# A memset behind every indirect DMA of a routed feed-forward kernel, with the wait moved from the next DMA to the next memset

### Which function is being tuned?

```python
# x: (16, 512, 512); fside = u = v: (16, 1, 512, 16); cond: (16, 512)
def cond_ref(x, u, v, b, W, fc_bias):
    z1 = einsum('bfi,bir->bfr', x, v[:, 0]) / 512
    z = einsum('bfr,bor->bfo', z1, u[:, 0]) / 16
    y = einsum('bfi,oi->bfo', x, W) + fc_bias + z + b
    return gelu(y, approximate=False)

def ffn_ref(x, w_router, b_router, w1, b1, w2, b2):     # 16 blocks of 128, top 4
    xf = x.reshape(-1, 512)
    prob = softmax(xf @ w_router + b_router)
    mask = 1 for the 4 blocks of highest prob, else 0   # (8192, 16)
    h = relu(einsum('nd,ebd->neb', xf, w1b) + b1b)      # w1b: (16, 128, 512)
    return einsum('neb,ebd,ne->nd', h, w2b, mask) + b2  # w2b: (16, 128, 512)

return x + ffn_ref(cond_ref(x, fside, fside, cond, W, fc_bias), ...)
```

### What does the change do?

`rest()` is the memset behind an indirect DMA. Before, it stands behind the row sends alone, and GpSimd waits for it before it goes on. Now GpSimd waits, ahead of each memset, for the memset before it, and issues the next DMA without a wait. The function is also called behind each result send.

```diff
             def rest():
 
+                if paced[0] > 0:
+                    pool.wait_ge(g_pace, paced[0])
                 pool.memset(pace[:, :], 0.0).then_inc(g_pace, 1)
                 paced[0] += 1
-                pool.wait_ge(g_pace, paced[0])
 
@@ def send(j, c):
                     out=yt, out_offset=bass.IndirectOffsetOnAxis(ap=ids[:, j % 8, c:c + 1], axis=0),
                     in_=yss[result_buffer(j)][:, c, :], in_offset=None, bounds_check=ROWS * TOPK - 1,
                     oob_is_err=False).then_inc(s_y[result_buffer(j)], 16)
+                rest()
```

### What did one profiled run look like?

The page is one execution under the profiler, slowest core; times in us unless marked ns, Lnnn a source line. Parts: engine busy times, 40 slices in busy tenths (PEclk is TensorE's granted clock), DMA queues, the critical chain, the costliest instruction groups (busy, mean ns, idle before and its releaser), DMA issues.

```text
span 1251.9 us, 18221 instructions
## 1 busy us (share of the span) xinstructions
PE 899.4 (72%) x4924; PEld 692.9 (55%) x4924; DVE 825.8 (66%) x1964; ACT 586.5 (47%) x1061; POOL 614.5 (49%) x845
## 2 busy tenths in 40 slices
PE   8888789898999898989897886988888980000000
PEld 7655557666777676766675664766767760000000
DVE  4453446665766566666655775866777857987777
ACT  6443447555665656565655663765565550000000
POOL 1566665666666666656666576544545541000000
PEclk9997989999999999999999896999999995555555
DMA  5787578787878877878776785878877658999999
GB/s 183 261 290 249 206 243 308 265 279 260 278 264 281 267 262 265 270 253 282 253 278 245 263 300 207 267 246 268 277 245 233 211 192 365 416 427 427 430 429 391
DMA packets 103237, 354.85 MB, mean 283 GB/s; under 512 B 29961, under 2 KB 29961, under 8 KB 92384
## 3 DMA queue, kind: packets, MB, share of 16 engines
q1 hardware_dynamic: 59104, 217.21, 51.5%
q0 software_dynamic: 43936, 136.37, 27.6%
q10 hardware_dynamic: 96, 0.10, 0.0%
HBM read 200.47 MB, written 169.65 MB: 296 GB/s over the span
## 4 chain that ended last, share of the span: by engine, by line
PE 54%; DMA 13%; DVE 10%; issue 9%; another core or an unknown queue 6%; ACT 6%; ACTq 1%; DVEq 1%; POOL 0%; POOLq 0%; SPq 0%
PE lay L1079 12%; PE yps L1212 11%; DMA w2l<-yt 10%; PE hid L1184 9%; PE trn L1169 8%; PE hid L1189 6%; DVE gsb L755 3%; PE hid L1065 2%; PE trn L1099 2%; DVE stx L946 2%; DMA outT<-ys 2%; ACT gsb L589 2%; PE rps L1114 2%; PE lay L1084 1%
## 5 line engine op out<-in xcount | busy, mean ns | idle before, releaser
L755 DVE TENSOR_TENSOR gsb<-trn,gsb 128x512 fp32r<-128x512 f32 x286 | 191.6, 686 | 240.2 <-ACT gsb L589 178.0
L509 POOL DMA_INDIRECT yt<-ys,ids x218 | 234.8, 1077 | 197.0 <-ACT ys L648 121.6
L482 POOL DMA_INDIRECT xg<-grow,ix x224 | 220.3, 983 | 134.9 <-issue 56.2
L1169 PE MATMUL trn<-idf,gr 128*128 128x128 f32 x1144 | 183.8, 285 | 88.1 <-DVE gsb L755 73.6
L1169 PEld LDWEIGHTS trn<-idf,gr 128*128 128x128 f32 x1144 | 138.4, 145 | 152.7 <-DVE gsb L755 106.7
L1079 PE MATMUL lay<-w2l,xs 128*128 128x512 f32 x768 | 198.7, 410 | 0.0
L589 ACT ACTIVATE gsb<-trn 128x512 fp32r<-128x512 f32 x286 | 171.4, 600 | 30.2 <-PE trn L1169 16.1
L1079 PEld LDWEIGHTS lay<-w2l,xs 128*128 128x128 f32 x768 | 148.4, 197 | 32.1
L617 ACT ACTIVATE hv<-hid,b1c 128x512 f32<-128x512 f32 (+1 forms) x94 | 52.6, 584 | 201.0 <-PE hid L1189 139.7
L1184 PE MATMUL hid<-gsb,w1c 128*128 128x512 f32 (+1 forms) x576 | 134.3, 377 | 7.6 <-issue 7.4
L1212 PE MATMUL yps<-w2c,hh 128*128 128x512 f32 x368 | 136.6, 453 | 4.3 <-issue 3.8
(11 more groups left out here) (185 smaller groups left out, 1540.1 us busy)
## 6 DMA issues: line engine op xcount, KB each, us to landing
gr<-xg SPq DMA_DIRECT2D x49, 1056.0 KB
xs<-yt SPq DMA_DIRECT2D x16, 2048.0 KB, 19.5
w2l<-yt SPq DMA_DIRECT2D x15, 2048.0 KB, 19.6
gr<-xg SPq DMA_DIRECT2D x45, 528.0 KB
stx<-xT SPq DMA_DIRECT2D x64, 256.0 KB, 4.5
outT<-ys SPq DMA_DIRECT2D x31, 512.0 KB, 20.4
xg<-xrow SPq DMA_DIRECT2D x16, 528.0 KB
w2f<-xrow SPq DMA_DIRECT2D x16, 512.0 KB
```

The source lines that it names most:

```text
L482: pool.indirect_dma_start(out=xg, out_offset=bass.IndirectOffsetOnAxis(ap=ix[:, row_buffer(b), q, k:k + 1], axis=0), in_=grows[row_buffer( ...
L509: pool.indirect_dma_start(out=yt, out_offset=bass.IndirectOffsetOnAxis(ap=ids[:, j % 8, c:c + 1], axis=0), in_=yss[result_buffer(j)][:, c, ...
L755: dve.tensor_tensor(gsb[:, :, LO, c * P:(c + 1) * P], trn[n % 2][:, :].rearrange("p (k t) -> p k t", k=KC), gsb[:, :, HI, c * P:(c + 1) * ...
L1169: last = pe.transpose(trn[n % 2][:, k * P:(k + 1) * P], gr[:, j % 2, c, k * P:(k + 1) * P], idf[:, :])
```

### How fast was the old version?

| | |
|---|---|
| median of three runs | 1265.92 us |
| lowest, highest run | 1255.97, 3117.09 us |
| the profiled execution: its time, its span | 1253.67, 1251.9 us |
| TensorE busy | 899.4 us (72%) |
| VectorE busy | 825.8 us (66%) |
| GpSimd (POOL) busy | 614.5 us (49%) |
| ScalarE busy | 586.5 us (47%) |
| mean granted clock of TensorE | 0.881 |

### What was expected?

GpSimd was taken not to bound the kernel; the chain gave TensorE 54%. Minus 0 to 1 us at the start plus about 0.5 us at the end meant no measurable change: 1260 us expected, range 1250 to 1273.

### What happened to the run time?

New time over old: 1.0572, so slower.

| | before | after |
|---|---|---|
| median of 10 runs | 1257.57 us | 1329.77 us |
| ratio to before | | 1.0572 (95% interval 1.0542 to 1.0602) |
| the profiled execution: its time, its span | 1253.67, 1251.9 us | 1340.78, 1338.7 us |
| TensorE busy | 899.4 us (72%) | 925.9 us (69%) |
| GpSimd busy | 614.5 us (49%) | 656.4 us (49%) |

The change makes the kernel slower by 5.7%, some 72 us at the medians. (One of the ten runs of each kernel was disturbed, 3117.09 and 2331.85 us, and the ratio leaves these out; the median of 1265.92 us shown above, of three runs, had the first of them among it.)

What follows compares the result with a forecast made beforehand.

Steps and rivals of the forecast that it cites:

- the memsets behind the result sends: GpSimd's queue, result sends: 286 added memsets of 0.12 to 0.13 us, 36 us of GpSimd, only the last tile's on the path.
- The 0.4 to 0.8 us at the end: Last tile's result sends: added memset time on the path, shifting the final loads and sums by about 0.4 to 0.8 us.
- GpSimd does not bound these two kernels: Whole span: GpSimd busy 614.5 of 1251.9 us, 0% of the chain apart from the hand-over to the final sums.
- most results: Result sends: most results GpSimd sends wait for ScalarE's copy out of PSUM, 121.6 us in total.
- the step that ended at GpSimd: 256 row sends: 0 to 0.25 us saved each, at most some 35 us, on an engine that then waits for copies.
- The strongest way to slower: Result and row buffers: GpSimd's lateness handed on, all 36 us of memsets reach the path, 1296 us; slower by over 2%: 0.10.
- The way to faster: Row sends: the 34.0 us of waits for the memset were on the path, 1226 us; faster by over 2%: 0.06.

### Why was the prediction wrong?

The prediction was 1260 us, in a range of 1250 to 1273, with 84% for no change; the kernel took 1329.77 us, ratio 1.0572.

**The main cause.** Taking the wait away from behind the row sends cut the mean step from one row send to the next from 1.51 to 1.33 us, and while row sends follow so closely, TensorE's semaphore updates, which tell ScalarE and VectorE that its results are there, come up to 13.5 us after its recorded ends, from at most 9.7 us before (both between 50 and 250 us). With this half of the change alone the kernel took 1329.91 us, ratio 1.06 (1.0559 to 1.0642), which is the whole loss. Idle time of ScalarE and VectorE that ended with such a late update, with no recorded instruction just before it, was 154 us before and 295 us after, and 295 us with this half alone. With the step made long again by three memsets that no DMA waits for (1.71 us), it took 1252.74 us, ratio 0.9933 (0.9898 to 0.9967). So what counts for the loss is the step, and not whether a DMA waits. Nor is it mainly the memset that now runs beside the next DMA: with no memset at all, at a mean step of 1.32 us, the kernel took 1310.23 us, which leaves at most some 20 us of the loss to it. In all these kernels the step was lengthened by memsets or waits; that a longer step by another means does the same was not tested.

**Right: the memsets behind the result sends cost next to nothing.** They were put at 36 us of GpSimd's own time, off the path but for 0.4 to 0.8 us at the end. Alone they made the ratio 1.0049 (0.9998 to 1.01), and in the stage with result sends alone 24 tiles took 221.9 us with them and 221.3 without. Even the time on GpSimd's queue was put too high: a result send follows the one before it after 1.30 us without the memset and after 1.29 us with it. The 0.4 to 0.8 us at the end are too little to be seen in these times.

**Right: GpSimd does not bound these two kernels.** It was 49% busy before and after, had 0% of the chain in both, and after the change it waited longer for ScalarE's copies (197.5 us, from 121.6 at the same lines). But "most results" wait was read too widely: 121.6 us are 67 waits among 286 result sends, about one a tile.

**Wrong: the step that ended at GpSimd.** The prediction took the row sends' saving of 0 to 0.25 us each as harmless, because GpSimd "then waits for the copies anyway", and put it into its sum as minus 0 to 1 us; alone it made the kernel some 74 us slower (1329.91 against 1255.84 us). The saving itself was sized rightly for one send, 0.18 us in the mean (256 times 0.25 us would be 64 us, though, and not the 35 us written, which are the waits' total). The term priced the change only as time on GpSimd's queue. It did not ask what a closer train of DMAs does to the other engines, which also happens in the first stage, from 42 to 206 us in the kernel before, where rows are sent and no results yet. There the changed kernel lost 29.7 us.

**Wrong: an item that stood in the profile was passed over.** The chain before gave 6% of the span to "another core or an unknown queue" in a program on one core, and ScalarE had 50.8 us of waits at one line that the profile puts down to "remote", that is to no instruction of the program. Those waits, 154 us in all, ended with TensorE's late updates, which were already there at a mean step of 1.51 us: from 50 to 250 us the stretches in which one was over 0.5 us late add up to 69.6 us, and with two waited memsets behind each row send (mean step 1.69 us) to 2.6 us. The prediction gave them no term.

**The strongest way to slower was the wrong one.** It had GpSimd's 36 us of new memsets handed on to the buffers, 1296 us. The measured loss is twice that and does not come from the memsets. The way to faster, 34 us of waits won back, had the sign wrong: the waits were spreading the sends, and without them the kernel lost time.

**Why longer steps do not simply win.** From a mean of 1.55 us on, GpSimd itself gets on the path: its share of the chain is 0% at 1.51 us, 10% at 1.55 with two memsets that no DMA waits for, and 12% at 1.69 with two waited ones. Those kernels took 1245.61 us (ratio 0.9855, 0.9794 to 0.9916) and 1254.29 us (ratio 1.001, 0.9958 to 1.0063).

**What stays open.** What holds TensorE's updates back was not found: the issuing of the DMAs, their transfers, or something that both share. Two things in the traces narrow it. Late updates tend to come when a train of row sends has ended: with the wait behind row sends taken away and nothing else changed, 24 of 31 late updates between 50 and 250 us came where GpSimd's next DMA began more than 2.6 us after the last one; those pauses are 68 of the 200 us. And in the longest wait after the change, while no update came, the DMA engines were not full (their busy share is the last number but one):
```profile
60.00:62.00 2.00, 0.00 (x0) 0.00 (x0) 0.00 (x0) 0.00 (x0) 1.64 (x5) 0.50 0.46 180
62.00:64.00 2.00, 0.00 (x0) 0.00 (x0) 0.00 (x0) 0.00 (x0) 1.82 (x4) 0.50 0.68 270
64.00:66.00 2.00, 0.00 (x0) 0.00 (x0) 0.00 (x0) 0.00 (x0) 0.10 (x1) 0.50 0.35 135
```
Nor is it known why a kernel with no memset at all took 1310.23 us and one with unwaited memsets 1329.91 us at steps of 1.32 and 1.31 us, nor why a mean step of 1.55 us made the kernel faster than both 1.51 and 1.71 us.

### What carries over to other kernels?

A wait that looks useless on an engine with time to spare can be setting the spacing of its DMAs; before it is taken away, or more DMAs are put close together, ask what the other engines do while such a train runs. When a chain names "another core or an unknown queue" in a program on one core, look for the semaphore behind it: compare when its producer ended with when the waiting engine began. If a gap between DMAs helps, try its length in small steps from both sides, as here a mean of 1.3 us was too short and 1.7 us gained no more than 1.55.

### What did the runs show of the hardware?

- TensorE's semaphore updates can come long after its recorded ends while GpSimd sends rows by indirect DMA: 13.4 us late after the change, at 66.5 us. Late ones can come in bunches. Between 336.71 and 336.93 us after the change five updates came 0.05 to 0.06 us apart, for groups of matmuls among which each group of three on `yps` was recorded with about 0.9 us. Work cannot have been done at such intervals, so there at least it was the signal that was late.
- The Trainium skill, page "Perfetto Trace Analysis", section "Summary: the profiler window per engine type", says that the end shown for a TensorE instruction is an estimate and that the spreading of semaphores is not in the window. This case agrees: the matmul at 52.46 us is shown with its 0.64 us, and its update came at 66.51 us.
- The Trainium skill, page "SBUF — State Buffer", section "Who interferes with whom", says that a DMA never contends with a compute engine. No run here tests a port. What the runs show is an effect of DMAs on compute engines by some way: a change of 0.18 us in the mean spacing of GpSimd's row sends made TensorE's results visible later and the kernel 5.7% slower.
- A memset that waits for the one before it follows it closely: three took 0.47 us together, and the next DMA came 0.15 us after them. The idle time ahead of the DMA was 0.28 or 0.57 us where it waited for the memset, 0.18 us where it did not, and 0.30 us where no memset stood between two DMAs.
